# Both expert ramps of a two-layer gated attention and mixture-of-experts kernel reordered

### What is the reference?

```python
x = x + tanh(g_xattn[0]) * xattn0(layernorm(x), ctx, ctx)
x = x + tanh(g_ffn[0]) * ffn0(layernorm(x))       # argmax expert: LN, relu MLP, sigmoid gate
x = x + tanh(g_xattn[1]) * xattn1(layernorm(x), ctx, ctx)
x = x + tanh(g_ffn[1]) * ffn1(layernorm(x))       # argmax expert: gelu MLP times softmax score
```

### What does the change do?

In both layers SyncE reads the experts of eight tiles and the blocks of thirteen into registers before the loads, sends four weight loads (three before) ahead of the rows and then one after every second row load. In layer 0 the eighteenth and nineteenth scatter (counted from zero) go ahead of the `pow` of group 6, and both layers scatter more late rows ahead of the `pow` of group 7 (layer 0: groups 5 and 6; layer 1: group 5). The pick of the last group moves ahead of the first `hat` in layer 1, and one step later into the ramp in layer 0; layer 0's columns of group 6 move from the attention into the ramp, on VectorE and ScalarE. TensorE gets extra 512-column products on unused data (`warm_up`) before the first tile: two in layer 0, with `prep_value(1)` between them, and four in layer 1. The ranks of the last group go one ramp step later. In layer 0 the statistics of groups 6 and 7 go to steps of their own; the early table's operations are put between the four rows of `residual` in step 6.

```diff
-    STATS = (((3, 4), (5,), (6, 7)), ((2, 3, 4), (5, 6), (7,)))
-    NS, NR, NO = 8, 16, 8
-    SCATTERS = (((3, 0),) * 6, ((0, 2), (2, 1), (3, 1), (3, 1), (3, 1), (3, 0)))
+    STATS = (((3, 4), (5,), (), (6,), (7,)), ((2, 3, 4), (5, 6), (7,)))
+    NS, NR, NO, NF = 8, 16, 8, 4
+    SCATTERS = (((3, 0),) * 5 + ((5, 0),), ((0, 2), (2, 1), (3, 1), (3, 1), (3, 1), (3, 0)))
...
-                def load_stage(s):
+                def load_stage(s, known=None):
                     wait_table(s)
-                    expert = load_table(sp, eid, s, 1, E - 1)[0]
+                    expert = load_table(sp, eid, s, 1, E - 1)[0] if known is None else known[s]
...
-                def load_rows(s):
+                def load_rows(s, known=None):
                     wait_table(s)
-                    block = load_table(sp, blk, s, 1, DUMMY)[0]
+                    block = load_table(sp, blk, s, 1, DUMMY)[0] if known is None else known[s]
...
-                for s in range(3):
-                    load_stage(s)
+                wait_table(0)
+                experts = load_table(sp, eid, 0, NS, E - 1)
+                for s in range(NF):
+                    load_stage(s, experts)
+                blocks = load_table(sp, blk, 0, CHUNK, DUMMY)
                 for s in range(CHUNK):
-                    load_rows(s)
-                    if s + 3 < NS:
-                        load_stage(s + 3)
+                    load_rows(s, blocks)
+                    if s % 2 and NF + s // 2 < NS:
+                        load_stage(NF + s // 2, experts)
...
-                scatter_rows(l, gone, max(early, (NB - 3) * GT))
+                middle = max(early, (NB - (1, 2)[l]) * GT)
+                scatter_rows(l, gone, middle)
                 pow_b(l, NB - 1)
-                scatter_rows(l, max(early, (NB - 3) * GT), TILES)
+                scatter_rows(l, middle, TILES)
...
-                    if b is not None:
+                    if b is not None and (l, b) != (0, NB - 2):
                         columns(l, b)
...
+                    if (l, s) == (0, 0):
+                        columns(0, NB - 2)
...
-            def residual(l, i):
+            def residual(l, i, table):
...
+                def row(j):
                     tt = i * GT + j
+                    return dve.scalar_tensor_tensor(ROW[:, tt, 0:D + E], pO4[:, j // 2, j % 2, 0:D + E], rden[:, tt:tt + 1],
+                                                    X[:, tt, 0:D + E], ALU.mult, ALU.add)
+                if table:
+                    dve.wait_ge(s_full, l + 1)
+                    made = mark(dve.tensor_scalar(full_i[:, :], fcnt_i[:, :], 7, None, ALU.logical_shift_right))
+                after(recip)
+                row(0)
+                if table:
+                    after(made)
+                    made = mark(dve.tensor_copy(full[:, :], full_i[:, :]))
+                row(1)
+                if table:
+                    after(made)
+                    ends = mark(dve.tensor_tensor_scan(fend[:, :], ones[0:1, 0:E], full[:, :], 0.0, ALU.mult, ALU.add))
+                    made = mark(dve.tensor_scalar(fskip[:, :], full[:, :], -1.0, float(REGION), ALU.mult, ALU.add))
+                row(2)
+                if table:
+                    after(ends)
+                    ends = mark(dve.tensor_tensor(fpast[:, :, :], iota_s[0:1, 0:CHUNK].unsqueeze(2).to_broadcast(te),
+                                                  fend[:, :].unsqueeze(1).to_broadcast(te), ALU.is_ge))
+                row(3).then_inc(s_x1, 1)
+                if table:
+                    after(made)
+                    after(ends)
+                    made = mark(dve.tensor_tensor(fjump[:, :, :], fpast[:, :, :], fskip[:, :].unsqueeze(1).to_broadcast(te),
+                                                  ALU.mult))
+                    ends = mark(dve.reduce_sum(eid_f[:, 0:CHUNK], fpast[:, :, :], X_AXIS))
+                    after(made)
+                    made = mark(dve.reduce_sum(blk_f[:, 0:CHUNK], fjump[:, :, :], X_AXIS))
+                    after(ends)
+                    dve.tensor_scalar(eid[:, 0:CHUNK], eid_f[:, 0:CHUNK], float(E - 1), None, ALU.min)
+                    dve.tensor_scalar(taken_end[:, 1:E + 1], fend[:, :], float(CHUNK), None, ALU.min).then_inc(s_taken, 1)
+                    after(made)
+                    dve.tensor_tensor(blk[:, 0:CHUNK], blk_f[:, 0:CHUNK], iota_s[0:1, 0:CHUNK], ALU.add).then_inc(s_eid, 1)
...
-                        if b == EARLY + 1:
-                            early_table(l)
                         if b == EARLY + 2:
                             early_taken(l)
+                    if l == 0 and 0 < i < G - 2:
+                        shift_a(0, i + 2)
                     for g in stats_in_step(l, i):
                         if (l, g) != (0, 3):
                             stats_a(l, g)
-                    if i + 2 < G and (l, i) != (0, 0):
-                        shift_a(l, i + 2)
+                    if l == 1 and i + 2 < G:
+                        shift_a(1, i + 2)
                     if (l, i) == (0, 1):
                         gate_scale()
-                    if b is not None:
+                    if b is not None and (l, b) != (0, NB - 2):
                         route_columns(l, b)
-                    residual(l, i)
+                    residual(l, i, b == EARLY + 1)
...
+                if l == 1:
+                    route_pick(1, NB - 1, NB - 2)
...
-                    if i == -3:
-                        route_pick(l, NB - 1, NB - 2 if l == 1 else None)
-                    if i == -1:
+                    if i == -2 and l == 0:
+                        route_columns(0, NB - 2)
+                        route_pick(0, NB - 1)
+                    if i == -3 and l == 1:
+                        route_columns(1, NB - 1)
+                    if i == 0:
                         route_slot(l, NB - 1)
-                        if l == 1:
-                            route_columns(1, NB - 1)
-                    if i == 0 and l == 0:
-                        route_columns(0, NB - 1)
                     if i == 1:
+                        if l == 0:
+                            route_columns(0, NB - 1)
...
+            def warm_up(count):
+
+                for k in range(count):
+                    pe.matmul(pK[:, :], ident[:, :], ctxT[:, 0:W], start=True, stop=True)
...
                     prep_gate(1)
+                    warm_up(1)
+                    prep_value(1)
+                    warm_up(1)
+                else:
+                    warm_up(4)
...
-                    if i == -1:
-                        if l == 0:
-                            prep_value(1)
+                    if i == 0:
                         ranks(l, NB - 1)
```

More of the change, by code:

```diff
@@ L786, in residual @@
                 two = rden[:, part].rearrange("p (b j) -> p b j", b=2)
-                link(dve.reciprocal(two, pO4[:, :, :, VW - 1]))
+                recip = mark(dve.reciprocal(two, pO4[:, :, :, VW - 1]))
                 if (l, i) == (0, 0):
                     dve.wait_ge(s_xz, 1)
-                for j in range(GT):
+                te = [1, CHUNK, E]
+                def row(j):
                     tt = i * GT + j
-                    ins = dve.scalar_tensor_tensor(ROW[:, tt, 0:D + E], pO4[:, j // 2, j % 2, 0:D + E], rden[:, tt:tt + 1],
-                                                   X[:, tt, 0:D + E], ALU.mult, ALU.add)
@@ L794, in residual @@
[L794 to L812, removed]
@@ L851, in first_groups @@
                 shift_a(0, 0)
+                value_bias()
                 stats_a(0, 1)
-                value_bias()
                 shift_a(0, 1)
```

### What does the profiler show before the change?

One profiled execution on the slowest core, in us unless ns is written; L12 is line 12 of the kernel. 1 busy time (PEld: TensorE's weight loads), 2 busy tenths in 40 slices (PEclk: granted clock), 3 DMA queues, 4 the chain that ended last, 5 costly groups with the idle time before them and its releaser, 6 DMA issues.

```text
span 308.7 us, 8451 instructions
## 1 busy us (share of the span) xinstructions
PE 265.2 (86%) x2192; PEld 234.3 (76%) x2192; DVE 216.1 (70%) x1074; ACT 188.6 (61%) x602; POOL 181.3 (59%) x208
## 2 busy tenths in 40 slices
PE   7898699834999999999988897884499999999990
PEld 7666477523989999999975655553399999999990
DVE  3899878954497889888775697788648465665550
ACT  2777679640677879788807887762075656666640
POOL 6255888751777745555635358885177757455553
PEclk9999989995699999999999999997569999999997
DMA  7996110146778998998129001115767798998700
GB/s 200 342 408 274 35 45 31 50 157 173 197 207 243 284 266 245 273 257 240 37 53 245 0 17 44 50 49 167 209 174 212 227 288 244 277 262 257 228 24 0
DMA packets 39966, 53.97 MB, mean 175 GB/s; under 512 B 5707, under 2 KB 26321, under 8 KB 39664
## 3 DMA queue, kind: packets, MB, share of 16 engines
q1 hardware_dynamic: 35088, 43.94, 49.4%
q0 software_dynamic: 4544, 9.09, 8.2%
q10 hardware_dynamic: 288, 0.40, 0.5%
HBM read 43.00 MB, written 11.36 MB: 176 GB/s over the span
## 4 chain that ended last, share of the span: by engine, by line
PE 55%; DVE 13%; POOL 11%; issue 10%; DMA 3%; ACT 3%; POOLq 1%; SPq 1%; DVEq 0%; ACTq 0%
PE bank L1212 22%; PE pO L1223 21%; POOL sorted_rows L379 8%; PE bank L1200 3%; PE bank L1039 2%; DVE ROW L792 2%; POOL ROW L368 2%; DMA sorted_rows<-ROW,slot 2%; DMA rows<-sorted_rows 2%; DVE bnB L684 2%; PE pO L1150 2%; PE pO L1039 1%; ACT xn L480 1%; POOL rA L327 1%; PE pO L1095 1%
## 5 line engine op out<-in xcount | busy, mean ns | idle before, releaser
L558 ACT ACTIVATE hT<-bank,stage 128x128 f32<-128x128 f32 x312 | 88.3, 366 | 29.3 <-PE bank L1212 27.8
L1212 PE MATMUL bank<-rT,stage 128*128 128x128 f32 x624 | 88.8, 288 | 0.0
L1223 PE MATMUL pO<-W,hT 128*128 x624 | 83.1, 278 | 0.0
L1212 PEld LDWEIGHTS bank<-rT,stage 128*128 128x128 f32 x624 | 80.7, 202 | 0.8 <-DVE rT L927 0.4
L1223 PEld LDWEIGHTS pO<-W,hT 128*128 128x128 f32 x624 | 76.9, 195 | 0.3 <-issue 0.3
L379 POOL DMA_INDIRECT sorted_rows<-ROW,slot x64 | 63.3, 989 | 20.5 <-issue 19.9
L413 POOL DMA_INDIRECT out_dram<-ob,rows x39 | 37.9, 972 | 27.0 <-DVE ob L946 18.3
L413 POOL DMA_INDIRECT x_rows<-ob,rows x39 | 37.9, 971 | 26.5 <-DVE ob L955 17.4
L911 DVE TENSOR_SCALAR hat<-rows 128x128 f32<-128x128 f32 x78 | 27.6, 354 | 25.4 <-DMA rows<-sorted_rows 24.2
L368 POOL TENSOR_TENSOR ROW<-pinB,minus_half 128x8 f32<-128x8 f32 (+1 forms) x16 | 21.8, 1360 | 30.4 <-DVE pinB L730 30.3
L1200 PE MATMUL bank<-ident,hat 128*128 128x128 f32 x78 | 23.0, 295 | 13.4 <-DVE hat L911 13.0
(11 more groups left out here) (180 smaller groups left out, 421.1 us busy)
## 6 DMA issues: line engine op xcount, KB each, us to landing
stage<-in_EX_dram SPq DMA_DIRECT2D x78, 323.0 KB
rows<-sorted_rows SPq DMA_DIRECT2D x78, 72.0 KB, 3.2
W<-in_W_dram SPq DMA_DIRECT2D x2, 2048.0 KB, 13.6
X<-x_rows SPq DMA_DIRECT2D x8, 276.0 KB, 5.1
X<-in_x_dram SPq DMA_DIRECT2D x8, 256.0 KB, 6.4
ctxT<-in_ctxT_dram SPq DMA_DIRECT2D x8, 256.0 KB, 6.6
sorted_rows<-pad_rows SPq DMA_DIRECT2D x18, 72.0 KB
sorted_rows<-ROW,slot POOLq DMA_INDIRECT x64, 2.4
```

Of the source, the lines that this page charges most:

```text
L558: ins = act.activation(hT[s % 3][:, part], pH[s % 3][:, part], func, bias=stage[s % NS][:, F + c:F + c + 1])
L1212: ins = pe.matmul(pH[s % 3][:, part], stage[s % NS][:, part], rT[s % 3][:, :], start=True, stop=True)
L1223: ins = pe.matmul(pO[:, s % 2, 0:D], hT[s % 3][:, c * P:(c + 1) * P], W2[l][:, bass.ds(experts[l][s] * F + c * P, P)], start=c == 0, stop= ...
```

### How fast was the old version?

| | before |
|---|---|
| median time | 310.01 us |
| profiled execution: time, span | 310.53 us, 308.7 us |
| PE, DVE, ACT, POOL busy | 86%, 70%, 61%, 59% |
| layer 0: first row load issued, second row landed | 69.54 us, 73.44 us |
| layer 0: pick of the last group between the first `rT` and the next `hat` | 74.07 to 76.05 us |
| layer 0: first W2 product done | 83.05 us |
| layer 1: first row load issued, first W2 product done | 215.26 us, 229.49 us |
| W1 product of one tile in the chain, granted clock 0.50 / 1.00 | 1.91 us / 0.89 us |

### Faster or slower?

Change in run time: -0.85%.

The changed kernel takes 308.65 us (median of 20 runs, 305.72 to 312.39) against 310.74 us (20 runs, 308.3 to 312.6). The ratio is 0.9915 with a 95% interval of 0.9887 to 0.9942: faster by 0.9%, about 2.6 us, where 9 us were forecast. The time lies outside the forecast range (296.0 to 306.5 us), and a change within 1% had been given a chance of 0.10.

What follows compares the result with a forecast made beforehand. The prediction took the serial chain from last early scatter to first products as the bound in both layers. Layer 0 gives 5 us (6 before a deduction), layer 1 4 us: together 9 us, 301.0 us, range 296.0 to 306.5 us.

Steps and rivals of the forecast that it cites:

- A ramp that ends earlier moves the end by as much: Both layers' expert stages: TensorE runs at about 1.9 us a tile behind the ramp, so a shorter ramp saves its full gain.
- Scatters 3 us earlier: Layer 0: the last two early scatters, put ahead of a power, go about 3 us earlier, the first row load with them.
- its way to no gain: Both layers: four weight loads collide with last scatters and first rows, extra half-clock products hold TensorE; all gain lost, 311 us.
- The pick out of layer 1's ramp, 2 us: Layer 1: the pick, from 220.36 to 222.56 us, moves out of the ramp into idle time of VectorE.
- The extra products, 3 us less what they block: Layer 1: three or four first blocks at full clock give 3 us, but the products may still run when the first tile is ready.
- Second row load 1 us earlier: Layer 1: the second row's load, issued at 216.91 us before the change, should go out 1 us earlier.

### Why was the prediction right in direction and wrong in size?

The main cause of the 2.6 us: layer 1's ramp (the start of its expert stage, up to the first W2 product) got shorter by about 3 us, and layer 0's expert stage gave its ramp's gain back. With layer 1's pick of the last group and its columns alone put back into the ramp, the kernel takes 311.25 us, 1.0003 of the kernel before; with the power of layer 0's last group alone put ahead of four scatters again, it takes 305.27 us, 0.9837.

The span of each trace, cut at starts on TensorE (the end of a stage is that of its last W2 product), in us:

| part | before | changed | power put ahead, layer 0 | pick put back, layer 1 |
|---|---|---|---|---|
| start to last weighted values, layer 0 | 64.19 | 66.67 | 64.69 | 64.83 |
| to first W2 product | 17.43 | 14.66 | 15.23 | 14.42 |
| to the end of layer 0's experts | 72.82 | 76.80 | 73.36 | 76.64 |
| to last weighted values, layer 1 | 58.58 | 59.18 | 59.13 | 58.73 |
| to first W2 product | 14.59 | 11.16 | 10.99 | 13.78 |
| to the end of the span | 81.09 | 82.03 | 79.60 | 79.70 |

The lines behind the two ramps, from the timeline of PE before the change:

```profile
64.19 1.21 PE L1095 MATMUL pO<-V,prT 128*128 128x137 f32 x8 [0.27 <-ACT prT L521]
...
81.62 1.43 PE L1223 MATMUL pO<-W,hT 128*128 x8
...
213.02 2.19 PE L1095 MATMUL pO<-V,prT 128*128 128x137 f32 x8
...
227.61 1.88 PE L1223 MATMUL pO<-W,hT 128*128 x8
```

In the changed kernel layer 1's are 217.31 and 228.47, as shown above, and layer 0's:

```profile
66.67 2.20 PE L1119 MATMUL pO<-V,prT 128*128 128x137 f32 x8 [0.54 <-ACT prT L525]
...
81.33 1.06 PE L1257 MATMUL pO<-W,hT 128*128 x8
```

In its first and last part the changed kernel's trace is some 2 us longer than the two beside it, in which the code of these parts is the same; no step below rests on them.

- **"A ramp that ends earlier moves the end by as much": failed in layer 0, and this is the largest error.** 5 us were forecast for layer 0. The first W2 product came 2.8 us sooner after the attention (17.43 to 14.66; no run splits this gain), and the rest of the stage took 4.0 us longer (72.82 to 76.80). The forecast saw that the columns of group 6 (the gate values in the rows that are scattered) land in the ramp and took 1 us off, with the later weight loads, for both. It put nothing at the queue behind them: ScalarE makes those columns after its first hidden activations, GpSimd keeps four scatters and then the last group's power behind them, and VectorE, in order, stood 3.53 us in front of the columns that need that power, with the next tile's normalisation behind. With the power alone put ahead of those four scatters the wait is gone, the rest of the stage takes 73.36 us, and the kernel 305.27 us, about 2.4 us less than the changed kernel (0.9915 to 0.9837). The intervals of the two times just overlap; the traces agree with them, as all five kernels traced with the late power have the wait (1.36 to 3.86 us) and the longer stage (74.94 to 77.17 us), and both with the power put ahead have neither (73.36 and 73.72 us).
- **Scatters 3 us earlier, "and the first row load with them": the first half held, the second not.** Measured from the last weighted values, layer 0's last early scatter went from 2.86 us behind them to 0.74 us ahead of them, but the row load only from 5.35 to 4.98 us behind: the distance from the scatter's start to the row load grew from 2.49 to 5.72 us, with four 323 KB weight loads sent 1.47 us before the scatter. With the early table (experts and blocks of the first 13 tiles) put back as a block, the loads went 3.32 us before the scatter and the distance was 3.80 us. In all seven traces with four loads the row load went out 6.6 to 7.7 us behind the first of them, whether the last scatter had started 1.4 or 3.3 us behind it: the rows go by the loads, and a still earlier scatter would probably not have brought them sooner. The forecast named this collision as its way to no gain and priced it at under 1 us here. The Trainium skill ("DMA: Bandwidth & Descriptors", "Queues, rings and completion order") says that a DMA engine takes turns between its queues packet by packet; scatters that land late beside loads of another queue agree with that.
- **The pick out of layer 1's ramp, 2 us: right in size, in part for another reason.** Put back, with its columns, it cost 2.7 us. The forecast looked at VectorE's gap before the third normalisation, which does come back: 1.44 us of idle TensorE, after which its second and third W1 product take 2.01 and 1.48 us instead of 1.16 and 1.14 us, together 2.6 us and about as much as the first W2 product is later. The forecast left out a second way: by a power and the columns the pick leads to ScalarE's exponential, a table load of 1.28 us and the first hidden activation, which comes 3.0 us later (12.43 instead of 9.40 us after the last weighted values) and which the first W2 product needs. Which of the two ways ends last isn't separated by a run. The Trainium skill ("ScalarE: Activation LUTs", "What ACT_TABLE_LOAD costs") gives 1,283 ns for the load, as the traces do, and a drain of about 1,380 ns, which they don't show: from the start of the exponential to that of the activation 1.54 us passed.
- **The extra products, 3 us less what they block: right in sign, somewhat high.** Without them layer 1's first two W1 products take 2.08 and 1.92 us instead of 1.16 us each and the kernel 1.9 us more (ratio 0.9976). (The 1.91 us that the forecast gave to the first W1 product before the change were of the second; the first took 2.01 us.) The extra products ended 0.5 us after the first two normalisations, and VectorE waited 0.68 us for the transposition behind them. That held ScalarE's exponential up by about 0.2 us: it came 7.86 us after the last weighted values, and 7.66 us without the products. The cost of the pick and of the products together (4.6 us) is more than layer 1's whole gain in the trace (3.43 us): the two overlap, and were forecast at 4 us together with the rows.
- **Second row load 1 us earlier, in layer 1: hardly.** It is issued directly behind the first, as forecast (0.53 us after it, where it was 1.65 us). But the first went out 0.9 us later after the last weighted values than before (3.17 us, before 2.24 us), so the second gained only 0.2 us (3.70 us, before 3.89 us).
- **The attention was taken as unchanged.** Layer 1's took 58.58 us before and 59.18 us in the changed kernel; with the early table as a block 58.45 and 58.93 us in two kernels, with it between the residual's rows 58.73 us in another. That the table between the rows costs time there is not shown.

Open is why all three parts put back together (the power, the table, and a line at the start that alone does nothing) take 305.03 us, no less than the power alone.

### What carries over to other kernels?

When work moves into a ramp, follow each in-order queue behind it, across engines, until it comes back to the engine that the ramp feeds: one late result here held GpSimd, then VectorE, then TensorE. A scatter that was issued 3.6 us earlier helped the rows by 0.4 us here, as four larger loads had gone out 1.5 us ahead of it, so price a landing from rows with the same neighbours. And follow every way to the first product: here TensorE's own products and ScalarE's exponential, table load and activation ended close together.

### What did the runs show of the hardware?

One and the same order of instructions starts in two ways. The first weighted values of layer 0 came at 16.25 to 16.82 us in five of the eight traces and at 18.09 to 18.51 us in three. In two of the three, eight products of 136 columns near 11 us took 2.15 us instead of 1.18 us. In the third, the changed kernel's, these took 1.19 us, but behind a wait of TensorE for 1.52 us the granted clock fell to 0.50 and two products of 512 columns took 2.06 us instead of 1.10 us; after the same wait in another trace they took 1.10 us. By the last weighted values of layer 0, 0.9 to 2.0 us of the difference are left (64.65 to 64.86 us against 65.74 to 66.67 us in the changed kernel and its variants). How much of the 6.7 us over which the times of the changed kernel spread comes from it isn't shown. The Trainium skill ("TensorE: Matmul & The Clock Gate", "What's actually happening") says that the number of slow products at the start varies from run to run of one kernel; the two traces that are slow from the start agree with that, the third, whose clock fell after a wait, is another case.
